# Routed rows accumulated into the residual by the gather itself, in place of gathers and GpSimd additions

## The edit

For tiles 2 to 7 each gather has `compute_op=add` and X as its target, so that the row is added to the residual in the transfer. Gathers to one tile stand one behind another: each waits for the one before it of the same parity of tile. The additions on GpSimd and their semaphore are gone. For tiles 2 and 3, two gathers a tile are issued before the pipeline, one a tile in each of slots 0 and 1; those of tiles 4 to 7 follow, one a slot, from slot 2 on. The moments of tiles 2 and 3 move one slot back. Tiles 0 and 1 keep plain gathers and VectorE's sum.

```diff
-        FETCH = {i: (4 + (i - 1) // TOPK, (i - 1) % TOPK) for i in range(1, 1 + 4 * TOPK)}
-        ADD_ROWS = {0: ((2, 0), (2, 1), (2, 2)), 1: ((3, 0), (3, 1), (3, 2)), 6: ((4, 0),), 7: ((4, 1), (4, 2)), 9: ((5, 0),),
-                    10: ((5, 1), (5, 2)), 14: ((6, 0),), 15: ((6, 1), (6, 2)), 17: ((7, 0),), 18: ((7, 1), (7, 2))}
-        COMBINE = {1: 2, 2: 3, 8: 4, 11: 5, 16: 6, 19: 7}
+        FETCH = {0: ((2, 2), (3, 2)), 1: ((2, 3), (3, 3))}
+        for t_ in range(2 * TB, NT):
+            for k_ in range(TOPK):
+                FETCH[2 + TOPK * (t_ - 2 * TB) + k_] = ((t_, k_),)
+        COMBINE = {2: 2, 3: 3, 8: 4, 11: 5, 16: 6, 19: 7}
...
             def gather(t, k):
-                if t >= 2:
-                    pool.wait_ge(variance_v, norm_count(2, t - 2))
                 z = TOPK * t + k
-                pool.indirect_dma_start(yk[:, t % 2, k, :], None, slots_y,
-                                        bass.IndirectOffsetOnAxis(slot[:, z:z + 1], 0)).then_inc(gathered[t % 2], 16)
+                pool.indirect_dma_start(yk[:, t, k, :], None, slots_y,
+                                        bass.IndirectOffsetOnAxis(slot[:, z:z + 1], 0)).then_inc(gathered[t], 16)
+
+            def gather_add(t, k):
+
+                z = TOPK * t + k
+                pool.wait_ge(gathered[t % 2], 16 * (TOPK * (t // 2) + k))
+                pool.indirect_dma_start(X[:, t, :], None, slots_y,
+                                        bass.IndirectOffsetOnAxis(slot[:, z:z + 1], 0), compute_op=ALU.add
+                                        ).then_inc(gathered[t % 2], 16)
...
-            power2(0)
-            power2(1)
-            for t in range(TB, 2 * TB):
-                for k in range(TOPK):
-                    gather(t, k)
+            pool.wait_ge(x_shared_v, NT)
+            for n in range(TB):
+                power2(n)
+                for t in range(TB, 2 * TB):
+                    gather_add(t, n)
...
-            def add_rows(t, step):
-
-                r, n = t % 2, 3 * (t - TB) + step
-                if step == 0:
-                    pool.wait_ge(gathered[r], 16 * TOPK * (t // 2 + 1))
-                    ins = pool.tensor_tensor(yk[:, r, 0:2, :], yk[:, r, 0:2, :], yk[:, r, 2:4, :], ALU.add)
-                elif step == 1:
-                    pool.wait_ge(rows_added_g, n)
-                    ins = pool.tensor_tensor(yk[:, r, 0, :], yk[:, r, 0, :], yk[:, r, 1, :], ALU.add)
-                else:
-                    pool.wait_ge(rows_added_g, n)
-                    ins = pool.tensor_tensor(X[:, t, :], X[:, t, :], yk[:, r, 0, :], ALU.add)
-                ins.then_inc(rows_added_g, 1)
-
-            pool.wait_ge(x_shared_v, NT)
...
-                for t, step in ADD_ROWS.get(i, ()):
-                    add_rows(t, step)
-                if i in FETCH:
-                    gather(*FETCH[i])
+                for t, k in FETCH.get(i, ()):
+                    gather_add(t, k)
...
                 if i in COMBINE:
-                    dve.wait_ge(rows_added_g, 3 * (COMBINE[i] - TB + 1))
+                    dve.wait_ge(gathered[COMBINE[i] % 2], 16 * TOPK * (COMBINE[i] // 2 + 1))
                     moments3(COMBINE[i])
```

More of the change, by code:

```diff
@@ L305, in build @@
              "values_p values_high_a values_low_v outputs_p x_after3_v").split()]
-        (signs_a, rows_added_g, x_scaled_v, x_rounded, xq_turned_p, xq_copied_a, diagonal_v, bit_scaled_v,
+        (signs_a, x_scaled_v, x_rounded, xq_turned_p, xq_copied_a, diagonal_v, bit_scaled_v,
          bit_low_g, transform_p, transform_copied_a, butterfly_v,
@@ L310, in build @@
          x_after4_v, stored) = [sem(n) for n in (
-             "signs_a rows_added_g x_scaled_v x_rounded xq_turned_p xq_copied_a diagonal_v bit_scaled_v "
+             "signs_a x_scaled_v x_rounded xq_turned_p xq_copied_a diagonal_v bit_scaled_v "
              "bit_low_g transform_p transform_copied_a butterfly_v feature_scale_v "
```

## The computation

```python
routed = jnp.einsum('enh,ne->nh', y, comb)      # four experts for each token
x = x + (routed + sg * shared)
x = x + _L1_xattn_ref(_layernorm(x, axis=-1), ctx_2048, itok_BxS_0_1023, ...)   # 16 heads
x = x + _L1_ffn_ref(_layernorm(x, axis=-1), ...)
```

## The kernel as it stood

| | before |
|---|---|
| time, median of 3 runs | 572.34 us (570.43 to 573.94) |
| the profiled execution | 572.58 us, its span 570.7 us |
| TensorE busy | 494.5 us (87%) |
| VectorE busy | 446.4 us (78%) |
| GpSimd busy | 331.7 us (58%) |
| gathers into `yk` on GpSimd | 32, 32.9 us |
| GpSimd on the chain that ended last | 10% of the span |

### One profiled run, no edit

How to read it: one execution, slowest core, us unless ns; L and a number is a source line. 1 busy time by engine, 2 the same in 40 slices (tenths; PEclk the granted TensorE clock), 3 DMA queues, 4 the chain that set the end, 5 groups by cost and what they waited for, 6 DMA issues and landing times.

```text
span 570.7 us, 11095 instructions
## 1 busy us (share of the span) xinstructions
PE 494.5 (87%) x3334; PEld 433.5 (76%) x3338; DVE 446.4 (78%) x1374; ACT 352.7 (62%) x909; POOL 331.7 (58%) x316
## 2 busy tenths in 40 slices
PE   0699989989799998995568999999999999589794
PEld 0477767877698997994358999999999998346582
DVE  4789967966879897855667888989899987859784
ACT  2344547343567675763228887888888889756543
POOL 2547671014368886416698899898777873451300
PEclk9999989999999999996587999999999999959998
DMA  8144454312364656545820000010000000000001
GB/s 279 38 120 138 133 156 121 89 55 65 106 201 113 192 159 202 145 134 148 277 65 29 18 22 28 21 29 1 3 1 2 2 1 2 0 1 0 20 18 38
DMA packets 27960, 45.24 MB, mean 79 GB/s; under 512 B 5696, under 2 KB 18848, under 8 KB 27264
## 3 DMA queue, kind: packets, MB, share of 16 engines
q1 hardware_dynamic: 21056, 28.15, 16.3%
q0 software_dynamic: 3792, 10.74, 7.4%
q10 hardware_dynamic: 3056, 5.65, 3.0%
HBM read 34.63 MB, written 8.85 MB: 76 GB/s over the span
## 4 chain that ended last, share of the span: by engine, by line
PE 49%; DVE 22%; POOL 10%; issue 9%; ACT 5%; DMA 4%; SPq 1%; ACTq 0%; DVEq 0%; POOLq 0%
PE bank L1111 8%; PE bank L432 7%; PE bank L433 7%; PE bank L434 7%; PE bank L1555 5%; POOL yk L629 2%; PE bank L1313 2%; PE bank L1315 2%; PE bank L1314 2%; POOL Q_lo L678 1%; PE bank L1508 1%; DVE X L1676 1%; POOL Q L672 1%; DMA seg<-seg_dram 1%; POOL pr L665 1%
## 5 line engine op out<-in xcount | busy, mean ns | idle before, releaser
L601 POOL DMA_INDIRECT inb<-rows_kept,row_of x47 | 47.1, 1002 | 35.4 <-PE bank L1111 19.3
L984 ACT ACTIVATE pr<-sc,smin 128x256 f32<-128x256 f32 x128 | 63.6, 505 | 0.0
L678 POOL TENSOR_TENSOR Q_lo<-Q,Q_hi 128x512 fp32r<-128x512 f32 x32 | 41.5, 1296 | 15.3 <-ACT Q_hi L729 14.3
L2135 DVE CUSTOM_DVE_ANT_0 sc<-bank,bias 128x256 f32<-128x256 f32 x128 | 46.6, 421 | 0.0
L1624 DVE TENSOR_TENSOR pT_lo<-bank,pT_hi 128x512 fp32r<-128x512 f32 x64 | 41.2, 684 | 6.8 <-ACT pT_hi L729 6.6
L729 ACT ACTIVATE pT_hi<-bank 128x512 fp32r<-128x512 f32 x64 | 35.0, 596 | 15.1 <-PE bank L1111 14.7
L559 POOL TENSOR_TENSOR Wd<-wd_raw,Wd 128x512 fp32r<-128x512 f32 x13 | 16.8, 1293 | 42.2 <-ACT Wd L776 42.2
L672 POOL TENSOR_TENSOR Q<-Q,rot 128x512 f32<-128x512 f32 x32 | 41.1, 1283 | 0.0
L665 POOL TENSOR_TENSOR pr<-pr,srec 128x512 f32<-128x512 f32 x32 | 33.3, 1042 | 13.3 <-DVE srec L2142 13.2
L432 PE MATMUL bank<-K_hi,Q_hi 128*128 128x256 f32 x128 | 37.2, 291 | 4.3 <-POOL Q_lo L678 4.3
L629 POOL DMA_INDIRECT yk<-slots_y,slot x32 | 32.9, 1027 | 10.8 <-issue 5.5
(11 more groups left out here) (351 smaller groups left out, 1954.1 us busy)
## 6 DMA issues: line engine op xcount, KB each, us to landing
slots_y<-yb SPq DMA_DIRECT2D x47, 128.0 KB
wg_raw<-gate_up_dram SPq DMA_DIRECT2D x22, 256.0 KB, 2.6
bw<-bits_dram ACTq DMA_DIRECT2D x3, 1024.0 KB
wd_raw<-down_dram SPq DMA_DIRECT2D x16, 128.0 KB, 2.2
wo<-wo_dram SPq DMA_DIRECT2D x2, 1024.0 KB, 5.7
wd_raw<-down_dram SPq DMA_DIRECT2D x30, 64.0 KB, 2.4
gu_raw<-gate_up_dram SPq DMA_DIRECT2D x6, 256.0 KB, 3.6
X<-x_dram SPq DMA_DIRECT2D x2, 512.0 KB, 6.7
```

What stands on the lines that cost most here:

```text
L601: pool.indirect_dma_start(inb[:, j % NIN, :], None, rows_d, bass.IndirectOffsetOnAxis(row_of[:, j:j + 1], 0)).then_inc(slots_in[j % NIN], 16)
L678: pool.tensor_tensor(Q_lo[:, i % 2, :], Q[:, i % 2, :], Q_hi[:, i % 2, :].bitcast(F32), ALU.subtract).then_inc(queries_low_g, 1)
L984: e = act.activation(pr[:, i % 2, z, :], sc[:, i % 2, z, :], ACT.Exp, bias=smin[:, i % 2, z:z + 1], scale=-1.0, accum_out=ssum[:, i % 2, z ...
L2135: dve.tensor_tensor_reduce(sc[:, r, z, :], bank[2 + h][:, u * S:(u + 1) * S], bias[:, TB * b_ + u, :], 1.0, 3.0e38, ALU.add, ALU.min, smin ...
```

## Measured

The kernel now needs 0.58% less time.

| | before | after |
|---|---|---|
| median time | 572.37 us (20 runs) | 568.52 us (20 runs) |
| range | 567.19 to 576.38 us | 564.14 to 573.02 us |
| ratio to before | | 0.9942, 95% interval 0.9918 to 0.9965 |
| profiled execution, its span | 572.58 us, 570.7 us | 569.97 us, 568.2 us |
| GpSimd's busy time | 331.7 us | 329.2 us |

The change makes the kernel 0.58% faster, some 3.3 us by the ratio (0.0058 x 572.4).

The account below looks back on a forecast made before the run. GpSimd was taken to set the pace at the second attention's start, with TensorE nearly full from 300 to 400 us. Gains of 3.8 and 1.0 us summed to 4.8 us, forecasting 567.5 us, range 563.5 to 573 us.

Parts of the forecast that it names:

- 3.8 us to the second Q_lo: Start of the second attention: the second Q_lo comes 3.8 us earlier, on the path because VectorE's rotation waits for it.
- The granted clock: Perhaps a little more than the 4.8 us gain if TensorE's granted clock holds through the shorter gaps.
- 2.0 us gained by an earlier first Q: Before the first Q: four of eight gathers move behind it, so 2.0 us are gained towards the first Q_lo.
- - 2.5 us: First two slots of the second attention: two gathers moved into each add 2.5 us a slot on GpSimd.
- "About 1 us" from tiles 4 to 7: From 300 to 400 us, TensorE busy 96.15 of 100 us: dropping 11 us of GpSimd additions gives back about 1 us.
- The way to the slower side: GpSimd: accumulating gathers at 2 us, 24 costing 25 against 16.5 us dropped; kernel about 580 us; slower by over 1%: 0.12.
- VectorE waiting for rows to land: Before VectorE's moments: perhaps less than the 4.8 us gain if it waits for accumulating gathers to land.

## Review

### Why the prediction was right, and where its sum was wrong

The forecast was 567.5 us, a gain of 4.8 us; measured were 568.52 us and, by the ratio of 0.9942, a gain of some 3.3 us. The side and the mechanism were right; two of its terms were sized wrong, in opposite directions. Below, "behind the first gather" counts from the start of GpSimd's first gather of tile 0 in the same trace, and "scaling" is GpSimd's scaling of a pair's probabilities.

**The main cause of the gain** is that GpSimd's additions of rows are gone from slots in which TensorE and VectorE wait for GpSimd. By the traces the last scaling came 2.6 us earlier: 1.1 us of it up to the fourth pair of heads, where the additions of tiles 2 and 3 stood, and 1.5 us behind it, where those of tiles 4 to 7 stood. Leaving out those of tiles 2 and 3 alone, with plain gathers where they were, took the time to a ratio of 0.9938 (0.9901 to 0.9975), and the first scaling ended 4.2 us earlier, 40.0 against 44.2 us behind the first gather (3.4 us counted from the first Q, up to which the two kernels are the same). The change keeps about half of that, 2.1 us, because it puts dearer gathers in the same place.

**The step that failed: 3.8 us to the second Q_lo.** The forecast had the low part of the second pair's Q 3.8 us earlier and carried all of it to the end. The sum took two gathers in a slot at 2.5 us, the price of plain ones. An accumulating gather took 1.57 us where a plain one took 0.95, four of them stood ahead of that Q_lo, and it came 2.1 us earlier (39.0 to 36.9 us) and not 3.8. With the addition left out of the gather and all else as after, the gathers took 0.95 to 1.0 us and that Q_lo came 3.5 us earlier, near the forecast. So the chain of terms held up to there and the price of a gather was off by 0.6 us. Up to the last scaling the accumulation costs 2.6 us by the traces (218.5 against 215.9 us behind the first gather); by the timed runs 1.6 us (medians) to 2.9 us (ratios 0.9942 and 0.9892, whose intervals overlap). Nor did the early gain last: of 2.1 us at the second Q_lo 1.1 us were left at the start of the fourth scaling (60.8 to 59.7 us), and of 3.5 us with plain gathers 3.1 us. What took it back is not shown. The granted clock, from which the forecast hoped for a little more, gave nothing there: 0.50 in both kernels between 40 and 45 us behind the first gather, the lower of TensorE's two levels (1.2 of 2.4 GHz), after ten us in which it had been busy 5.7 us before and 4.9 us after; then 0.70 before and 0.68 after in the next five.

**2.0 us gained by an earlier first Q.** It came, 2.5 us earlier counted from the first gather (27.1 to 24.6 us), but bought nothing alone, since the gathers that had stood ahead of it returned in the next two slots, as the forecast's own - 2.5 us says. Plain gathers in the new order and plain gathers in the old one, neither with additions for tiles 2 and 3, ended the first scaling at 40.1 and 40.0 us. With the additions kept and tile 4's gathers two to a slot, the new order made the kernel slower (1.0040, 1.0009 to 1.0072).

**"About 1 us" from tiles 4 to 7.** The traces put it at 1.5 us: the stretch from the fourth to the last scaling fell from 160.3 to 158.8 us in both kernels that accumulate these tiles, and to 158.2 us when their additions were only left out. TensorE's idle time from 340 to 400 us fell from 1.45 to 0.22 us, with GpSimd as busy as before (54.8 and 54.6 us). The busy share did not show this, the waits did: four waits of TensorE for GpSimd, 1.5 us in all from 303.5 to 400 us, and none after.

**The way to the slower side** set an accumulating gather at 2 us against 0.95 and so 25 us against 16.5 us dropped. It cost 1.6 us; all 32 gathers together took 46.5 us and not 32.9 us, 13.6 us more, against 16.5 us dropped, and GpSimd's busy time fell by 2.6 us. That the gather would be dearer was right, and it took 2 us of the first slots' gain; but the kernel did not get slower, as the price stayed under what was dropped. Behind the fourth pair it cost only 0.6 us (158.8 against 158.2 us with plain gathers).

**VectorE waiting for rows to land** was named and came, 2.40 us before the moments of tile 2 (0.6 us with plain gathers). It took over from the wait for Q_lo, which left 0.23 us before the rotation, so the two limits now lie close.

**What stays open.** The timed runs don't settle how the gain divides: accumulating tiles 2 and 3 alone gave a ratio of 0.9998 (0.9967 to 1.0029), tiles 4 to 7 alone 0.9944 (0.9913 to 0.9974), while leaving out the additions of the same tiles gave 0.9938 and 1.0003. The two pairs point opposite ways. For tiles 4 to 7 the traces fit neither interval: up to the last scaling they show 1.3 us where the timed runs of the accumulating kernel give 1.5 to 5.0 us, and 2.6 us where those of the kernel without additions give 1.8 us at most. Within the traces, one for each kernel, the two kernels that accumulate tiles 2 and 3 gain 1.1 and 1.4 us up to the fourth scaling, and the two that accumulate tiles 4 to 7 gain 1.5 us behind it; I follow these, as each is taken between two events of one execution. The 1.5 us are the firmer: three kernels that keep the additions of tiles 4 to 7 as before agree there within 0.1 us, whereas kernels with the same instructions from the first gather to the first Q differ by up to 0.9 us, close to the 1.1 us. Why the part ahead of the first gather, with the same instructions, took from 258.5 to 262.4 us was not tried; the two traces with the longest, 262.3 and 262.4 us, had a granted clock of 0.98 from 100 to 200 us, the six others 1.00.

### What to carry to other kernels

Adding in the transfer moves work off an engine only as far as the gather's own issue doesn't grow: price it at its own measured duration, on the engine that issues it, and count those that stand ahead of the first result of a pipeline at full price. Before reordering, ask what returns one slot later; here an earlier first step was worth nothing while the same instructions followed it. When parts of a gain are as small as the scatter of whole runs, measure between two events of one trace, and compare kernels that are the same there to see how far that measure scatters.

### What the runs showed of the hardware

An accumulating gather of 128 rows of 1 KB took GpSimd 1.56 to 1.81 us (2.08 us once in another kernel), a plain one of the same rows 0.95 to 1.0 us as a rule and 1.66 us at most. The queue's packets rose from 3,792 to 6,096 for the same 10.74 MB, 96 more for each of the 24, and the packets' time from 7.4% to 9.3% of the 16 engines' span; without the addition they were 3,792 again. From 312 to 385 us, where nothing else is in that queue, there were 624 packets before, the 48 each of 13 gathers, and their time was 8.2% of the 16 engines'; after, there were 1,860 and it was 16.7%.

The Trainium skill, in Collectives: The Full Stack, under "The bandwidth ceiling: the fold count and why AG ≠ RS ≠ AR", says of a reduce in the DMA engines that the add needs two source reads and two descriptors for each chunk. The trace agrees in kind, with more packets, 144 where a plain gather has 48; it doesn't show which packets read what.

The gather's record ends before its rows are there: one ran from 269.82 us for 1.78 us, and the next on its tile was released at 278.11 us, 8.3 us after the first one's start, while 2.5 MB of weights were loading. The Trainium skill, in Perfetto Trace Analysis, under "DMA Instruction — SWDGE (GPSIMD)", says that the record's end is the end of the writing of descriptors, not of the transfer; the trace agrees, with those 8.3 us beside 1.78 us.
